# Two expert layers: the first shares leave and return by token halves, and one exponential changes its place

## What was changed

Before, the whole share array is stored by one transfer once both halves of the tokens are copied, and then spread a row at a time over all tokens. After, the queue stores the first token half, waits until it has arrived, spreads it for the first feature block of chunk 0, and then does the same for the second token half; the other block and chunk 1 follow as before. GpSimd waits for each half apart in the first two units. In the second layer ScalarE does the exponential of the router before the relu of the second unit and no longer after its square.

```diff
+    first_in = named("first_half_in")
...
     def sync(sp, ahead_of=None):
+        def spread_first(h):
+            for i in range(ROWS):
+                part = slice(i * P // ROWS, (i + 1) * P // ROWS)
+                sp.dma_start(wide[part, 0, 0, halves(h)],
+                             w_dram[ds(i, 1), halves(h)].rearrange("o n -> (o n)").partition_broadcast(P // ROWS))\
+                  .then_inc(first_in if h == 0 else wide_in[0][0], 16)
+
         def follow(c, slot, more):
...
-            for t in range(BLOCKS):
+            for t in range(1 if known(c) and c == 0 else 0, BLOCKS):
...
-        sp.wait_ge(wT_ready, NH)
-        sp.dma_start(w_dram, wT[:]).then_inc(wT_out, 16)
-        sp.wait_ge(wT_out, 16)
+        sp.wait_ge(wT_ready, 1)
+        for h in range(NH):
+            sp.wait_ge(wT_ready, h + 1)
+            sp.dma_start(w_dram[:, halves(h)], wT[:, halves(h)]).then_inc(wT_out, 16)
+            sp.wait_ge(wT_out, 16 * (h + 1))
+            spread_first(h)
...
+                    if known(k) and k == 0 and j == 0 and u < NH:
+                        pool.wait_ge(first_in if u == 0 else wide_in[0][0], WIDE)
+                        pool.wait_ge(square_done, SHARED + n + 1)
+                        pool.tensor_tensor(hw[:, j, u, :], h2[:, j, u, :], wide[:, j, 0, halves(u)],
+                                           ALU.mult).then_inc(weighted, 1)
+                        continue
...
-            for u in range(2):
-                unit(u, 0, u, h2)
+            unit(0, 0, 0, h2)
             act.wait_ge(sub_ready, 1)
             act.activation(sc[:], sb_[:], ACT.Exp).then_inc(scores_ready, 1)
-            for u in range(2, UNITS):
+            for u in range(1, UNITS):
                 unit(u, 0, u, h2)
```

## The computation

```python
# first expert layer: 64 experts, 6 of them taken
w_dense = jnp.zeros((T, E), jnp.float32).at[jnp.arange(T)[:, None], top_idx].add(topw)
h = relu2(jnp.einsum('th,eih->tei', x, w1))
h = h * w_dense[:, :, None]
routed = jnp.einsum('tei,ehi->th', h, w2)
shared = jnp.dot(relu2(jnp.dot(x, shared_up.T)), shared_down.T)
...
# second expert layer: 8 experts, 2 of them taken
probs = jax.nn.softmax(top_vals, axis=-1)
w_tok = jnp.zeros((N, E), dtype=x.dtype).at[rows, top_idx].add(probs)
h = jnp.square(jax.nn.relu(jnp.einsum('nc,ecd->ned', x_flat, w_fc)))
y = jnp.einsum('ned,edc->nec', h, w_proj)
out = jnp.einsum('nec,ne->nc', y, w_tok)
```

## Baseline

| what | value |
|---|---|
| time, median of 3 runs | 1454.25 us (1453.51 to 1458.26) |
| profiled execution, its own time | 1452.27 us |
| its span | 1450.5 us |
| TensorE busy with matmuls | 1365.4 us, 94% of the span |
| VectorE, ScalarE, GpSimd busy | 1079.7, 853.9, 462.1 us |
| the multiplication with the shares (L1662) | x96, mean 1374 ns |
| chain that ended last, by engine | PE 68%, DVE 18%, ACT 8%, DMA 2%, POOL 1% |

### Profiler output for the unedited kernel

How to read it: one execution, slowest core, us unless ns; L and a number is a source line. 1 busy time by engine, 2 the same in 40 slices (tenths; PEclk the granted TensorE clock), 3 DMA queues, 4 the chain that set the end, 5 groups by cost and what they waited for, 6 DMA issues and landing times.

```text
span 1450.5 us, 22073 instructions
## 1 busy us (share of the span) xinstructions
PE 1365.4 (94%) x7888; PEld 767.7 (53%) x7888; DVE 1079.7 (74%) x2468; ACT 853.9 (59%) x1745; POOL 462.1 (32%) x375
## 2 busy tenths in 40 slices
PE   0879999999999999999999999988999999999998
PEld 0534754754664574575475476475444444444443
DVE  8898899889789889989988988955599675613000
ACT  4577677678578667767767857755533333212432
POOL 5151161161153135116116115215064343200432
PEclk9999999999999999999999999979999999999999
DMA  3120030030021022003003002102283444100220
GB/s 108 43 94 16 16 124 9 8 116 22 17 76 62 17 66 73 16 16 123 16 2 124 15 17 77 33 17 94 69 232 101 117 128 117 59 0 0 78 97 29
DMA packets 39092, 88.70 MB, mean 61 GB/s; under 512 B 5384, under 2 KB 25352, under 8 KB 37840
## 3 DMA queue, kind: packets, MB, share of 16 engines
q1 hardware_dynamic: 38704, 87.23, 19.5%
q10 hardware_dynamic: 288, 0.14, 0.0%
HBM read 84.77 MB, written 2.59 MB: 60 GB/s over the span
## 4 chain that ended last, share of the span: by engine, by line
PE 68%; DVE 18%; ACT 8%; issue 3%; DMA 2%; POOL 1%; DVEq 0%; ACTq 0%; SPq 0%; POOLq 0%
PE bank L512 13%; PE bank L1812 12%; PE bank L1790 11%; PE bank L1911 5%; DVE m L1179 5%; PE bank L611 4%; PE bank L626 4%; DVE m L1183 3%; PE bank L574 3%; PE bank L541 3%; DVE conv L1082 3%; PE bank L606 2%; PE bank L617 2%; PE bank L628 2%; ACT conv L834 2%
## 5 line engine op out<-in xcount | busy, mean ns | idle before, releaser
L1082 DVE SCALAR_TENSOR_TENSOR conv<-bank,taps,conv 128x510 f32<-128x510 f32 x366 | 270.4, 743 | 27.7 <-ACT conv L820 18.4
L512 PE MATMUL bank<-rT,wf 128*128 128x512 f32 x512 | 253.8, 611 | 6.9 <-DVE conv L1093 4.1
L1662 POOL TENSOR_TENSOR ffn_weighted<-ffn_relu,ffn_wide 128x512 f32<-128x512 f32 x96 | 128.7, 1374 | 299.9 <-DMA ffn_wide<-ffn_shares 148.0
L1812 PE MATMUL bank<-ffn_weighted,feat 128*128 128x512 f32 x400 | 186.8, 595 | 3.8 <-POOL ffn_weighted L1662 3.8
L1790 PE MATMUL bank<-rT,feat 128*128 128x512 f32 x400 | 187.4, 595 | 0.0
L1325 POOL TENSOR_TENSOR sq<-sq,qsq 128x512 f32<-128x512 f32 x64 | 82.9, 1296 | 270.3 <-ACT sq L1008 269.6
L1673 ACT ACTIVATE ffn_relu<-bank 128x512 f32<-128x512 f32 x100 | 59.6, 596 | 182.3 <-PE bank L1790 182.3
L512 PEld LDWEIGHTS bank<-rT,wf 128*128 128x128 f32 x512 | 89.5, 191 | 87.9 <-issue 73.7
L1812 PEld LDWEIGHTS bank<-ffn_weighted,feat 128*128 128x128 f32 x400 | 76.0, 190 | 100.1 <-issue 98.2
L1790 PEld LDWEIGHTS bank<-rT,feat 128*128 128x128 f32 x400 | 76.0, 191 | 93.9 <-issue 93.1
L574 PE MATMUL bank<-rT,wz 128*128 128x512 f32 x256 | 115.3, 604 | 8.9 <-DVE m L1183 6.1
(11 more groups left out here) (235 smaller groups left out, 2612.0 us busy)
## 6 DMA issues: line engine op xcount, KB each, us to landing
z<-decay_rows SPq DMA_DIRECT2D x64, 384.0 KB, 4.0
ffn_wide<-ffn_shares SPq DMA_DIRECT2D x64, 256.0 KB, 5.3
feat<-in_L_chunks_dram SPq DMA_DIRECT2D x25, 512.0 KB, 4.2
wf<-in_wf_dram SPq DMA_DIRECT2D x8, 1024.0 KB, 4.9
wz<-in_wz_dram SPq DMA_DIRECT2D x8, 512.0 KB, 3.6
wo<-in_wo_dram SPq DMA_DIRECT2D x8, 512.0 KB, 3.8
ffn_wide<-ffn_shares SPq DMA_DIRECT2D x8, 512.0 KB, 4.0
m<-in_fT_dram SPq DMA_DIRECT2D x2, 512.0 KB, 5.1
```

The lines of the kernel that those rows point to most:

```text
L512: ins = pe.matmul(banks[bank_of(p, n)][:], wf[:, c, ORDER[n // NH], :], rT[:, c, halves(n % NH)], start=(c == 0), stop=(c == CT - 1))
L1082: dve.scalar_tensor_tensor(acc[:, :, k:], src[:, :, 0:T - k], taps[:, ORDER[n // NH], KS - 1 - k:KS - k], acc[:, :, k:], ALU.mult, ALU.add ...
L1662: pool.tensor_tensor(hw[:, j, u, :], h2[:, j, u, :], wide[:, j, u // NH % BLOCKS, halves(u % NH)], ALU.mult).then_inc(weighted, 1)
L1812: last = pe.matmul(banks[4 + 2 * c + h][:], chunk[:, slot, CT + t, c * P:(c + 1) * P], of, start=start, stop=stop, skip_group_check=True)
```

## Expected

It took TensorE's idle time, no more than 3.8 us over both expert layers, as the bound. Gains of 0.9 us in layer one, 1.2 in layer two and half the clock's 1.7, about 2.9, gave 1451.4 us, range 1448.9 to 1454.4.

## Measured

The edit hardly moved the run time (-0.37%).

The changed kernel took 1452.01 us (median of 22 runs, 1446.05 to 1460.59) against 1455.8 us for the kernel before (22 runs beside it, 1451.81 to 1468.99). The ratio is 0.9963, 95% interval 0.9947 to 0.9979: a gain of 5.4 us of 1455.8, between 3.1 and 7.7 (the two medians by themselves lie 3.8 us apart). The two profiled executions, however, are equally long: 1450.4 us of span after, 1450.5 before. So the spans of two traces don't show this change, and it has to be read from the stretches in which it acts.

The account below looks back on a forecast made before the run.

Parts of the forecast that it names:

- 0.9 us of idle time in the first layer: First expert layer: TensorE's wait for the first spread shares shrinks, less what the late second half gives back; 0.9 us net.
- 0.85 for the clock: First expert layer: half of the 1.7 us that the clock fall costs is counted as gained.
- 1.2 in the second layer: Second expert layer: TensorE's first multiplication of spread shares starts sooner, with nothing lost at the second half; 1.2 us gained.
- the idle time is the bound, 3.8 us at most: Both expert layers: TensorE idles 1.96 and 1.86 us before the first spread shares are multiplied; no more idle time exists.
- The clock's 1.7 us in the first layer, counted at even odds: First expert layer: after TensorE's wait the clock falls to 0.61 for 4.34 us, costing 1.7 us; its return about even odds.
- The first half 1.1 to 1.9 us sooner: Both layers: one copy less saves 0.5 us, a smaller first spread 0.6 to 1.4; first multiplication starts 1.1 to 1.9 sooner.
- The second half gives 1 us back in the first layer: First layer: second half is multiplied by 1054.8, TensorE wants it at 1053.8, so 1 us of the gain is lost.
- Nothing given back in the second layer: Second layer: the second half comes at about 1352.6 and is wanted at 1352.5, so no gain is lost.
- The exponential buys nothing: Second layer: moving the exponential gains nothing, since the chain before the copies runs through TensorE's first products (4.74 us), not VectorE.

## Review

### Why the prediction was right, and where its sizes were off

The prediction said 1451.4 us (1448.9 to 1454.4) and the kernel took 1452.01. It forecast a gain of 2.9 us from the 1454.25 of before; what was measured is 5.4 us (3.1 to 7.7), on a before of 1455.8. It gave 0.79 to a change within 0.3%; the ratio of 0.9963 lies just beyond, with an interval of 0.21 to 0.53% that holds that bound. The direction and the mechanism were right, the size too small. That the time itself was met to 0.6 us is in part luck: the starting value was 1.55 us low and the gain 0.9 us under the 3.8 us between the two medians, and the two errors cancel in part. Of the forecast's three terms, 0.9 us of idle time in the first layer, 0.85 for the clock and 1.2 in the second layer, the traces show 1.6, 1.7 and 1.4; the clock's was furthest off.

**The main cause.** In each expert layer TensorE stood still until the first spread shares had been multiplied, 1.94 us in the first layer and 1.83 in the second, and in the first layer the clock then fell and took 1.71 us more. The change brings the first token half sooner, so the stop is gone in the first layer (0.33 us is left, before the second unit), 0.40 us is left of it in the second, and the clock stays at 1.00 in both. From the first transpose to the second product of the second unit that is 16.79 to 13.40 us and 13.25 to 11.81 us, 4.83 us together. With the first layer changed alone that stretch was 14.03 us and the ratio to the kernel before 0.9968 (0.9949 to 0.9986). With a stop put back into the changed kernel's first layer (the first multiplication waiting for both halves) TensorE stood still for 3.77 us, the clock behind it was 0.57, the stretch 19.52 us, and the ratio 1.0004 (0.9982 to 1.0027).

**Term by term.**
- *That the idle time is the bound, 3.8 us at most.* Right as a bound on the idle time: 1.94 + 1.83 became 0.33 + 0.40, a gain of 3.0 us.
- *The clock's 1.7 us in the first layer, counted at even odds.* This is a term that was mis-sized. With a stop of 1.94 to 2.20 us in that place the clock fell in all four traces (the kernel before, the second layer changed alone, and the exponential moved alone, twice), by 1.71 us each time, and with the stop of 3.77 us put back it fell too. Without a stop before the first unit, or with one of 0.72 us, it fell in none of three. So it should have been counted nearly whole. The even odds came from the second layer, where the clock had stayed at 1.00 after a stop of 1.83 us. There it fell in two of four traces: after stops of 2.04 and 1.89 us, and not after 1.83 us in two others. The Trainium skill, page "TensorE: Matmul & The Clock Gate", section "What's actually happening", describes a gate with two levels set by how busy the engine has been of late, watched on a schedule that isn't tied to the kernel; the traces agree as far as nearly equal stops of the second layer (1.83 and 1.89 us) end in one level here and in the other there.
- *The first half 1.1 to 1.9 us sooner.* Too little for the first layer. From the transposes to the first multiplication it went from 10.18 us (1040.77 to 1050.95) to 7.94 (1043.11 to 1051.05), 2.2 us, and these are its parts: 0.4 for the copy, 0.65 for the store (3.00 to 2.35, which the forecast had left at 3.0), 1.15 for the spread (4.78 to 3.63). In the second layer it was 0.5, 0.3 (1.78 to 1.48) and 0.7 (3.92 to 3.25), 1.4 in all. The forecast's sum took 1.2 there, near the low end of its own 1.1 to 1.9, without saying why; the middle, 1.5, would have met it.
- *The second half gives 1 us back in the first layer.* Right in kind, too large: TensorE stopped 0.33 us before the second unit in the changed kernel and 0.82 us with the first layer changed alone. The second half was multiplied 12.1 and 12.4 us after the transposes, for 12.6 in the forecast (1053.4 - 1040.8): in the changed kernel its own store took 2.62 us (1048.64 to 1051.26) and not 3.0. With one whole store and half spreads that stop was absent, since GpSimd waited only 0.23 us for the second half after its first multiplication; but the first half came later, and the opening was 13.88 us.
- *Nothing given back in the second layer.* Right: no stop before its second unit in any trace.
- *The exponential buys nothing.* Right. Moved alone it gave 0.9976 (0.9954 to 0.9999) and, measured again, 0.9994 (0.9975 to 1.0013). Its 0.4 us on VectorE ends in front of TensorE, which is still at its first products: the shares then lie ready for 1.1 us instead of 0.7. With the second layer changed alone and the exponential left where it was, the second opening was 11.82 us, with the move 11.81.
- *Left out: VectorE.* The first layer also runs the gates of the next stage on VectorE. The waits of ScalarE between 1062 and 1290 (what it did, what it waited for, us in total, times, longest), before and then after:

```profile
ACT late_exps L1469 <- DVEq L1499: 11.5, 2, 7.6
```

```profile
ACT late_exps L1469 <- DVEq L1499: 31.3, 4, 13.1
```

  TensorE begins 3.4 us sooner, VectorE does not, and ScalarE now waits 31.3 us in all for it and once so long that TensorE stops for 0.29 us:

```profile
1082.82 1.98 PE L1806 MATMUL bank<-rT,feat 128*128 128x512 f32 x4 [0.29 <-ACT ffn_relu L1690]
```

  In the changed kernel the chain no longer goes through DRAM in the first layer, but from the first products over ScalarE to VectorE (from 1054.82 us on) and back to ScalarE. Two of its pieces, the longest on VectorE and the relu that TensorE waits for (start us, us, what):

```profile
1071.92 3.36 DVE late_fwd_den L1519
...
1082.19 0.59 ACT ffn_relu L1690
```

  Without its clock fall the stretch between the openings is 283.6 us in the changed kernel and 282.9 to 283.1 in all others. That stop makes most of the 0.6 us: around it the groups of TensorE start 2.17 and 1.82 us apart (1080.65, 1082.82, 1084.64), where they start 1.72 apart elsewhere. It was not tried apart, and the wait alone doesn't make it: with the first layer changed alone ScalarE waited 28.2 us, 12.1 at most, and TensorE didn't stop.

**Why the two traces are equally long.** The changed kernel's trace was 2.34 us later at its first opening, before anything of the change has run; 1.71 us of that is a clock fall at 1003 to 1008 that the kernel before didn't have. It lost another 1.71 us to a fall at 1331 to 1335, again with none in the kernel before. Eight traces reached the first opening at 1038.2 to 1043.5 us, the two latest being the two with a fall at 1003, and a fall that began at 1329 to 1335 was there in five of them (1.7 to 5.1 us) and absent in three. Whether the second layer's changes or the exponential's place have a part in that fall stays open: all five traces with it had one of them, but so had the one with the stop put back, which had no fall there, and the second layer's instructions ahead of it are the same in all.

### What to carry to other kernels

Where an engine that sets the end waits for the first piece of something that travels through memory, send the first piece by itself, and check when the second is wanted: here it could be multiplied 4.15 us after the first (1051.05 and 1055.20) at a cost of 0.33 us, as TensorE had some 3.6 us of work between the two (3.60 us busy from 1052.59 to 1056.51). Count a stop of TensorE with the clock that it may lose: 1.7 us here behind each of six stops of 1.9 to 2.2 us, and nothing behind two of 1.83 and seven of 0.15 to 1.30. Where in between it begins, and whether at the same length each time, these runs don't show. And judge a change of a few microseconds by the stretch in which it acts, cut at the same instructions in both traces, not by the spans.

### What the runs showed of the hardware

- A fall of the granted clock went to 0.50 each time, and its sum of (1 - granted clock) was 1.71 us or near a multiple of it in eight traces: 1.71 behind a stop of 2 us, 3.41 with one of 3.77, of which 2.6 fell on work, and 5.12 in some falls at 1331.
- Runs of one kernel gather by their mean clock: the changed kernel took 1448.06 us in the mean of the 9 runs at 0.992 and 1452.39 in the 8 at 0.989. Much of what looks like noise between its runs goes with the clock. At the same 0.989 the kernel before took 1454.4 us in the mean of 7 runs and 1455.0 in that of 8 others, 2.0 to 2.6 us more than the changed kernel, somewhat under the 3.0 us of idle time saved. The clock averaged 0.9897 over the changed kernel's 22 runs and 0.9879 over 54 of the kernel before, and 0.0018 of 1450 us is the other 2.6 us. This is rough, as 0.001 of clock is 1.45 us.
- The store's time is mostly fixed: 32 KB to DRAM took 1.78 us in the second layer, 16 KB took 1.48; in the first layer 256 KB took 2.98 and 128 KB 2.35. The Trainium skill, page "DMA: Bandwidth & Descriptors", section "Latency and other measured facts", speaks of a fixed cost of about 2 us; the 1.48 us here lie below that.
